# Low-rank gather turned on TensorE, base weights loaded in place, and the order of work in a batch rearranged

### What does this kernel compute?

```python
# layer 0: x = x + ffn0(cond0(x))
Bx = einsum('bni,bri->bnr', x, B0[ids0]);  c = einsum('bnr,bor->bno', Bx, A0[ids0])
H = c @ W.T + b;  z = c @ A
weights = gate(H[:, odd tokens, :8], z[:, odd tokens] @ LiMEs.T)   # scaled by global maxima, softmax, top 2, sigmoid
x = x + H + ((z * repeat(weights @ LiMEs, 2)) @ Bmat) * 0.5
# layer 1: x = x + ffn1(cond1(x))
y = x @ base_weight.T + base_bias + (x @ A1[ids1].T) @ B1[ids1].T
a_s = max(|y|, axis=-1) / 127;  a = clip(round(y / a_s)).astype(int8)
x = x + (a @ weight8.T) * a_s * weight_scale
```

### What does the change do?

The adapter rows A1 come in whole rows of 1024 values, half of them from SyncE's queue and half from GpSimd's, and TensorE turns them by eight transposes where they were gathered transposed. The base weights Wb get a tile of their own, where their low part is then written in place, and no ring of five staging buffers. The load and the store of a sequence are cut into halves, each with a semaphore of its own, and issued at other places of SyncE's queue. In a batch, the even projection and the low-rank work follow later, the update of x moves from the first to the second half of tile t + 1, and the last two int8 groups move to the end of the batch; the other engines' orders follow. Tile 1 uses the two accumulator banks for y. The warm-up has 70 transposes for 28, ScalarE does a first copy early, and some small tiles lie elsewhere in SBUF.

```diff
-WST = 5
-WARM_UP = 28
+WARM_UP = 70
...
+        a1_rows = at("a1_rows", 176, [P, D])
...
-        wst = [at(f"wst{s}", kb, [P, 2, HALF]) for s, kb in enumerate((176, 180, 184, 96, 100))]
...
+        wb_raw = at("wb_raw", 32, [P, KC, D])
...
+        def y_bank(t, half):
+
+            return acc[half] if t == 1 else pY[half]
...
-            sp.dma_start(a0_raw[:, :, :, :], A0).then_inc(a0_in, 16)
             sp.dma_start(b0_raw[:, :, :, :], B0).then_inc(b0_in, 16)
             for b in range(2):
                 sp.dma_start(odd_piece(b), x[b, :, 1]).then_inc(xo_in[b], 16)
             sp.wait_ge(ids_in, 16)
-            for b in range(NB):
+            for b in range(KH):
                 adapter = sp.value_load(ids_s[0:1, NB + b:NB + b + 1], min_val=0, max_val=NA1 - 1)
-                sp.dma_start(a1_raw[:, b, :, :], A1[bass.ds(adapter, 1)].rearrange("a p k r -> p (a k) r")
+                sp.dma_start(a1_rows[b * RK:(b + 1) * RK, :], A1[bass.ds(adapter, 1)].rearrange("a r d -> (a r) d")
                              ).then_inc(a1_in[b], 16)
+            sp.dma_start(a0_raw[:, :, :, :], A0).then_inc(a0_in, 16)
+            sp.dma_start(early_s[:, :], early).then_inc(early_in, 16)
...
-            def load_wb(i):
+            for i in range(2 * KH):
                 half, pair = divmod(i, KH)
-                wait_from(sp, wb_split, i - WST + 1)
-                sp.dma_start(wst[i % WST][:, :, :], Wb[half, :, 2 * pair:2 * pair + 2, :]).then_inc(wb_in[i % WST], 16)
+                rows = slice(2 * pair, 2 * pair + 2)
+                sp.dma_start(wb_raw[:, rows, half * HALF:(half + 1) * HALF], Wb[half, :, rows, :]).then_inc(wb_in[i], 16)
...
-            def load_x(b):
-                sp.dma_start(xr[b % 3][:, :, :, :], x[b]).then_inc(xm_in[b % 3], 16)
+            def load_x(b, part_of):
+                rows = slice(part_of * KH, (part_of + 1) * KH)
+                wait_from(sp, stored[b % 3][part_of], 16 * (b // 3))
+                sp.dma_start(xr[b % 3][:, :, rows, :], x[b, :, :, rows]).then_inc(xm_in[b % 3], 16)
...
-            def store(b):
-                sp.wait_ge(out_ready, 4 * b + 4)
-                sp.dma_start(out[b], xr[b % 3][:, :, :, :]).then_inc(stored[b % 3], 16)
+            def store(b, part_of):
+                rows = slice(part_of * KH, (part_of + 1) * KH)
+                sp.wait_ge(out_ready, 4 * b + 2 * part_of + 2)
+                sp.dma_start(out[b, :, :, rows], xr[b % 3][:, :, rows, :]).then_inc(stored[b % 3][part_of], 16)
 
             load_r1(1)
             sp.wait_ge(w8_conv, KC)
-            load_x(2)
+            load_x(2, 0)
+            load_x(2, 1)
             for b in range(NB):
+                if b >= 1:
+                    store(b - 1, 0)
+                    if b + 2 < NB:
+                        load_x(b + 2, 0)
+                if b + 2 < NB:
+                    load_r1(b + 2)
                 if b < LAST:
                     load_lora(b + 1)
-                if b + 2 < NB:
-                    load_r1(b + 2)
                 if b >= 1:
-                    store(b - 1)
+                    store(b - 1, 1)
                     if b + 2 < NB:
-                        sp.wait_ge(stored[(b - 1) % 3], 16 * ((b - 1) // 3 + 1))
-                        load_x(b + 2)
+                        load_x(b + 2, 1)
...
+            for b in range(KH, NB):
+                adapter = pool.value_load(ids_s[0:1, NB + b:NB + b + 1], min_val=0, max_val=NA1 - 1)
+                pool.dma_start(a1_rows[b * RK:(b + 1) * RK, :], A1[bass.ds(adapter, 1)].rearrange("a r d -> (a r) d")
+                               ).then_inc(a1_in[b], 16)
+            nc.gpsimd.memset(lora_r[:, :].bitcast(F32), 0.0).then_inc(lora_zero, 1)
...
                 if b < LAST:
-                    low_of_x1(2 * b + 2, 0)
-                    low_of_x1(2 * b + 2, 1)
+                    for t in range(2 * b + 2, 2 * b + 4):
+                        low_of_x1(t, 0)
+                        low_of_x1(t, 1)
                 if b >= 1:
                     add_out(b - 1, 2)
                     add_out(b - 1, 3)
-                if b < LAST:
-                    low_of_x1(2 * b + 3, 0)
-                    low_of_x1(2 * b + 3, 1)
...
-            act.dma_start(early_s[:, :], early).then_inc(early_in, 16)
+            act.wait_ge(masks, 6)
+            nc.scalar.copy(first_act[:, :], ident[:, 0:1])
...
+                integer_of(t)
+                copy_at(t)
+                if b < LAST:
                     factor_of_c(b + 1)
                     high_of_c(b + 1)
                     if b + 2 < NB:
                         mask_weights(b + 2)
-                integer_of(t)
-                copy_at(t)
-                if b < LAST:
...
+            for part_of in range(2):
+                ks = slice(part_of * KH, (part_of + 1) * KH)
+                dve.wait_ge(a1_turned, part_of + 1)
+                nc.vector.tensor_copy(bt[:, ks, :, RK:2 * RK], pG[part_of][:, :].rearrange("p (k b r) -> p k b r", k=KH, b=NB)
+                                      ).then_inc(a1_picked, 1)
...
                 t = 2 * b
-                if b < LAST:
-                    make_c(b + 1)
-                    low_of_c(b + 1)
                 quantise(t)
                 if b >= 1:
                     scale_out(b - 1, 0)
                     scale_out(b - 1, 1)
                 if b < LAST:
+                    make_c(b + 1)
+                    low_of_c(b + 1)
                     low_of_h(b + 1)
                     for c in range(4):
                         make_x1(b + 1, c)
+                quantise(t + 1)
                 if b >= 1:
                     scale_out(b - 1, 2)
                     scale_out(b - 1, 3)
-                quantise(t + 1)
...
+            for b in range(NB):
+                pe.wait_ge(a1_in[b], 16)
+            for k in range(KC):
+                last = nc.tensor.transpose(pG[k // KH][:, (k % KH) * P:(k % KH + 1) * P], a1_rows[:, k * P:(k + 1) * P], ident[:, :])
+                if k % KH == KH - 1:
+                    last.then_inc(a1_turned, 1)
...
             def bank_free(t, half):
                 if t == 0:
                     pe.wait_ge(u_split, half + 1)
+                elif t == 1:
+                    pe.wait_ge(ut_copied, half + 1)
+                elif t == 2:
+                    pe.wait_ge(quant_ready, half + 1)
                 else:
                     pe.wait_ge(quant_ready, 2 * (t - 1) + half + 1)
...
+                bank_free(t, 1)
+                product(t, 1, range(KC))
+                lora_b(t, 1)
                 if b < LAST:
                     project_even(b + 1)
-                bank_free(t, 1)
-                product(t, 1, range(0, 4))
-                if b < LAST:
-                    low_rank(b + 1)
-                    mixing(b + 1)
-                product(t, 1, range(4, KC))
-                lora_b(t, 1)
                 if b >= 1:
                     by_w8(b - 1, 0)
                     by_w8(b - 1, 1)
                 bank_free(t + 1, 0)
                 product(t + 1, 0, range(0, 2))
                 transpose_a(t)
+                product(t + 1, 0, range(2, 4))
+                if b < LAST:
+                    low_rank(b + 1)
+                    mixing(b + 1)
+                product(t + 1, 0, range(4, KC))
+                lora_b(t + 1, 0)
+                bank_free(t + 1, 1)
+                product(t + 1, 1, range(0, 2))
                 if b < LAST:
                     lora_a(b + 1)
-                product(t + 1, 0, range(2, 4))
+                product(t + 1, 1, range(2, 4))
                 if b < LAST:
                     update(b + 1, 0)
                     update(b + 1, 1)
-                product(t + 1, 0, range(4, 6))
+                product(t + 1, 1, range(4, 6))
                 if b < LAST:
                     update(b + 1, 2)
                     update(b + 1, 3)
-                product(t + 1, 0, range(6, KC))
-                lora_b(t + 1, 0)
+                product(t + 1, 1, range(6, KC))
+                lora_b(t + 1, 1)
                 if b >= 1:
                     by_w8(b - 1, 2)
                     by_w8(b - 1, 3)
-                bank_free(t + 1, 1)
-                product(t + 1, 1, range(KC))
-                lora_b(t + 1, 1)
...
-        "A1": adapters(given["L1_cond_lora_A_w"].transpose(0, 2, 1)),
+        "A1": given["L1_cond_lora_A_w"],
```

More of the change, by code:

```diff
@@ L122, in ffn_kernel @@
         qu_s = at("qu_s", 76, [P, P])
+        hs = at("hs", 76.5, [P, NB, NE])
+        logit = at("logit", 76.75, [P, NB, NE])
+        prob = at("prob", 77, [P, NB, NE])
+        gate = at("gate", 77.25, [P, NB, NE])
+        top8 = at("top8", 77.5, [P, NB, NE])
+        expand = at("expand", 77.75, [NM, NL])
+        amax = at("amax", 78, [P, 2])
+        gmax = at("gmax", 78.03125, [P, 2])
+        ginv = at("ginv", 78.0625, [P, 2])
+        stat = at("stat", 78.09375, [P, NB])
+        part = at("part", 78.125, [P, 4], I32)
```

(78 more changed lines are left out.)

38 lines of the change are left out of this document (3 added, 35 removed).

### What does the profiler show before the change?

One profiled execution on the slowest core, in us unless ns is written; L12 is line 12 of the kernel. 1 busy time (PEld: TensorE's weight loads), 2 busy tenths in 40 slices (PEclk: granted clock), 3 DMA queues, 4 the chain that ended last, 5 costly groups with the idle time before them and its releaser, 6 DMA issues.

```text
span 408.0 us, 5577 instructions
## 1 busy us (share of the span) xinstructions
PE 348.9 (86%) x2189; PEld 277.9 (68%) x2189; DVE 143.2 (35%) x322; ACT 90.8 (22%) x173; POOL 100.9 (25%) x100
## 2 busy tenths in 40 slices
PE   5399988778999759996799759977999779979994
PEld 4175456567788647875588648865788658868884
DVE  5325164653153303522054205340253205422244
ACT  0421172422223111312032202301131203220211
POOL 4500012364013400360024200440036002430225
PEclk9586999899999998999699989998899889999998
DMA  7999315320200160006100340016000520030022
GB/s 234 279 409 408 119 42 175 122 80 27 38 0 2 27 218 2 0 2 178 66 2 1 92 154 0 2 18 228 0 2 0 148 98 0 2 122 2 0 104 103
DMA packets 10143, 35.73 MB, mean 88 GB/s; under 512 B 1941, under 2 KB 3221, under 8 KB 8327
## 3 DMA queue, kind: packets, MB, share of 16 engines
q1 hardware_dynamic: 9330, 34.09, 25.2%
q10 hardware_dynamic: 532, 0.77, 0.7%
q0 software_dynamic: 256, 0.52, 0.5%
HBM read 23.84 MB, written 8.39 MB: 79 GB/s over the span
## 4 chain that ended last, share of the span: by engine, by line
PE 74%; DMA 15%; SPq 5%; DVE 3%; ACT 1%; issue 1%; POOLq 0%; POOL 0%; DVEq 0%
PE pY L905 14%; PE pY L906 13%; PE pY L907 13%; PE acc L949 12%; DMA xr<-in_x_dram 6%; DMA out_dram<-xr 5%; SPq L211 4%; PE pY L806 4%; DMA a_raw<-in_A_dram 3%; PE pG L881 2%; PE pG L882 2%; PE pY L921 1%; PE acc L776 1%; PE pG L776 1%; PE pT L933 1%; PE pY L823 1%
## 5 line engine op out<-in xcount | busy, mean ns | idle before, releaser
L905 PE MATMUL pY<-wb_hi,x1h 128*128 128x512 f32 x256 | 110.7, 432 | 20.8 <-DVE quant L703 17.3
L906 PE MATMUL pY<-wb_lo,x1h 128*128 128x512 f32 x256 | 105.0, 410 | 0.0
L907 PE MATMUL pY<-wb_hi,x1h 128*128 128x512 f32 x256 | 104.7, 409 | 0.0
L345 POOL TENSOR_TENSOR xr<-scaled,xr 128x512 f32<-128x512 f32 x28 | 35.6, 1283 | 194.2 <-DVE scaled L714 194.2
L905 PEld LDWEIGHTS pY<-wb_hi,x1h 128*128 128x128 f32 x256 | 51.2, 200 | 36.3 <-DVE quant L703 20.7
L907 PEld LDWEIGHTS pY<-wb_hi,x1h 128*128 128x128 f32 x256 | 51.0, 199 | 12.1
L338 POOL TENSOR_TENSOR x1h<-xr,x1h 128x512 fp32r<-128x512 f32 x32 | 41.3, 1301 | 69.8 <-ACT x1h L466 69.8
L906 PEld LDWEIGHTS pY<-wb_lo,x1h 128*128 128x128 f32 x256 | 51.1, 200 | 8.8
L949 PE MATMUL acc<-a_t,w_t 128*128 128x256 bf16 x448 | 51.4, 273 | 0.0
L949 PEld LDWEIGHTS acc<-a_t,w_t 128*128 128x128 bf16 x448 | 42.7, 98 | 8.4 <-issue 3.7
L493 ACT ACTIVATE a_bf<-quant 128x512 bf16<-128x512 f32 x32 | 19.7, 630 | 122.1 <-DVE quant L703 122.1
(11 more groups left out here) (148 smaller groups left out, 312.3 us busy)
## 6 DMA issues: line engine op xcount, KB each, us to landing
out_dram<-xr SPq DMA_DIRECT2D x7, 1024.0 KB, 4.2
xr<-in_x_dram SPq DMA_DIRECT2D x6, 1024.0 KB, 4.8
w_t<-in_W_dram SPq DMA_DIRECT2D x8, 512.0 KB, 16.0
wst<-in_Wb_dram SPq DMA_DIRECT2D x8, 512.0 KB, 15.9
xst<-in_x_dram SPq DMA_DIRECT2D x6, 512.0 KB, 9.4
xr<-in_x_dram SPq DMA_DIRECT2D x4, 512.0 KB, 11.5
lora_r<-b SPq DMA_DIRECT2D x24, 64.0 KB, 2.3
r<-ub SPq DMA_DIRECT2D x21, 64.0 KB, 2.4
```

What stands on the lines that cost most here:

```text
L345: nc.gpsimd.tensor_tensor(view, scaled[:, mp % 2, :].rearrange("p (m j n) -> p m j n", m=2, j=2), view, ALU.add).then_inc(out_ready, 1)
L905: nc.tensor.matmul(pY[half][:, :], hi, wb_hi[:, k, cols], start=(k == 0), stop=False)
L906: nc.tensor.matmul(pY[half][:, :], hi, wb_lo[:, k, cols], start=False, stop=False)
L907: nc.tensor.matmul(pY[half][:, :], lo, wb_hi[:, k, cols], start=False, stop=False)
```

### What were the times without the change?

| | |
|---|---|
| median of 3 runs | 412.64 us (408.2 to 413.58) |
| profiled execution, own time | 409.69 us |
| its span in the trace | 408.0 us |
| mean granted TensorE clock | 0.935 of full |
| busy: TensorE, VectorE, ScalarE, GpSimd | 348.9, 143.2, 90.8, 100.9 us |
| share of the chain that ended last: TensorE, DMA, issue on SyncE's queue | 74%, 15%, 5% |
| store of a sequence (1024 KB), issue to landing | 4.2 us |
| load of a sequence (1024 KB), issue to landing | 4.8 us |

### Faster or slower?

Change in run time: -10.5%.

The changed kernel took 367.63 us (median of 4 runs, 366.13 to 369.62) against 411.14 us for the kernel before in the same series; the ratio is 0.8947, with a 95% interval of 0.8866 to 0.9028. The profiled execution's span fell from 408.0 to 367.9 us, TensorE's busy time from 348.9 to 340.9 us, and the mean granted TensorE clock rose from 0.935 to 0.968. These are the largest waits of TensorE after the change (total us, times, longest us); they answer to the earlier trace rows.

The account below looks back on a forecast made before the run. The prediction took TensorE, busy 86% of the span, as the bound, its waits deciding; -40 (batches 2 to 6), -2 (batch 7), -3 (batch 0), -4 (prologue), +1 (tail) made -48 from 412.6, or 365 us, 8 in 10 between 355 and 379.

Parts of the forecast that it names:

- A batch falls to 36.3 us: Batch loop: without the load and quant waits, batches 2 to 6 fall from 44.2 to 36.3 us each, -40 us.
- The clock behind a wait: Batch loop: some slower clock after idle time, within the difference between batches of 36.3 and 44.2 us; no size given.
- The second half of the load is there before it is wanted, by little: Batch loop: second half lands 14 us after the end of the batch and is wanted after 16, no wait.
- the strongest rival: Batch loop: second half of store and load stays on the path; 4 us per batch return twice, about 405; no chance given.
- The cut transfers as what frees the load: Batch loop: first halves of store and load move into the batch, projection some 6 us plus 3.5 us later; load wait 17.8 us.
- The prologue gets 4 us shorter: Ahead of batch 0: whole-row gather shortens the 9.7 us adapter wait, clock up earlier despite added transposes, -4 us.
- Batch 0 gets 3 us shorter: Batch 0: accumulators used as banks remove two quant waits, but the transposes are met earlier, -3 us.
- 2.5 us where 1 was named: Last stage: batch 7 loses one quant wait, -2 us, and the tail carries two more scalings, +1 us.
- the forecast of 48 us: Whole kernel: the terms for prologue, batches and tail together, -48 us from 412.6, or 365 us.

### Why was the prediction right in its sum and wrong in two of its steps?

**The main cause.** The kernel got faster since two waits of TensorE in the batch loop went. Before, TensorE waited in each of five batches for the load of a sequence (17.8 us in all) and at the end of the batches for the quantised values (quant) that free its PSUM banks (17.3 us in 8 places; two of them belong to batch 0 and the start of batch 1). After the change neither is in the list of its waits. Each half was shown by itself. With the last two int8 groups of a batch (the int8 pair) put back from its end to between the halves of a tile, the quant wait was there again, 14.8 us in six places, and the kernel took 396.5 us, not 367.6. So VectorE's new order, which was left in, does not remove this wait by itself; whether the pair would do so in the old order was not tried. With only the even projection put back, the load wait was there again, 19.1 us in five places, and the kernel took 394.8 us in its one run. In batches 2 to 6 the account closes: the kernel before had 17.8 us of load wait, 10.7 us of quant wait and 15.1 us more busy time of TensorE (193.4 against 178.3) for the same work, 43.6 us in all, which is the measured difference of that stage.

**A batch falls to 36.3 us: right, and sized a little short.** The prediction took batch 1 of the kernel before, 36.3 us from its first product to its end, as what a batch costs without waits, and gave 40 us for five batches. A batch took 35.66 us and the five gave 43.6. The batch that served as the measure had a granted clock of 1.00 as well, so its 0.6 us more are not clock. With only the new queue of cut transfers put into the kernel before, a batch at 1.00 was busy for 36.29 us too, so these 0.6 us go with the old order of the work. Some 0.3 of them come with the quant wait itself, as a batch at 1.00 was busy for 36.0 us with only the int8 pair put back; what costs the rest stays open.

**The clock behind a wait: named, not priced.** The prediction spoke of some slower clock after idle time and left it inside the difference of two batches, with no term of its own. TensorE's busy time gave 15.1 of the 43.6 us. Five batches at the 36.28 us that the kernel before was busy for at a clock of 1.00 make 181.4 us, and it was busy for 193.4; so some 12 us are clock by this estimate, over a quarter of the loop's gain, and 3 us are the 0.6 us a batch of the step above. The granted clock of batches 2 to 6 was 0.92 to 0.96 before and 1.00 after. With the int8 pair back the waits came to 17.4 us more, and the busy time rose by 9.6 us as well: behind a wait of 2.48 us the 512-column matmuls started 0.43 us apart, where they otherwise start 0.23 us apart, in a stretch of some 3.5 us with a granted clock of 0.50, the lower of the two levels, 1.2 of 2.4 GHz. The Trainium skill, page "TensorE: Matmul & The Clock Gate", section "HAM oscillation — how this bites in real kernels", describes a kernel that waits for data in each iteration and starts each iteration with a slow clock. The traces agree for most batches: 0.92 to 0.96 granted with the waits of the kernel before, 1.00 in every one from batch 1 on in the changed kernel; but with the quant wait alone, two batches of five kept 1.00.

**The second half of the load is there before it is wanted, by little: right.** The prediction estimated 14 us after the end of a batch for its arrival and 16 for the need. The trace has about 14.5 and 15.5 (156.0 and 156.94 against 141.42). So the strongest rival, that this half stays on the path and the time is about 405 us, was kept off by one us of slack.

**The cut transfers as what frees the load: only half of it.** The prediction credited the earlier, halved transfers and the later projection together. Each is enough in its place. With whole transfers in the old queue order put back into the changed kernel it took 369.4 us, within the interval of the change, and waited 1.3 us once. With the new queue alone in the kernel before, the load wait fell from 17.8 to 1.0 us and the time to 389.1 us. The two remedies do not add up. The new order on VectorE and GpSimd, in which the last two int8 groups are scaled and added behind the end of a batch, makes the second half of the store later: 6.5 us behind that end, against 1.8 us with the queue change alone, and 6.4 us with the int8 pair alone put back on TensorE. So in the changed kernel the later projection is needed for the load.

**The prologue gets 4 us shorter: wrong, it got 3.8 us longer.** This is the first step that failed. The prediction counted the 9.7 us wait for the adapters as what would shrink, with a clock that is up earlier. The clock was up more (0.89 granted over this stage, 0.83 before). The wait did shrink, to 1.8 us for the rows and 3.4 us for the copies, but the projections of the odd tokens began at 18.42 us, not earlier than the 17.32 before: 70 warm-up transposes filled the time to 12.2 us, the rows were turned at 14 us, and VectorE, in its order, first copied A0, which the change loads later (8.4 us to landing, then the copies). Then came a wait that the diff holds and the prediction passed over: the bias tiles now lie under ub, so that ScalarE copies u into ub only when both bias rows have been moved, and these moves are issued behind 4 MB of Wb. In the changed kernel ub was written at 51.45 us, against 45.19 before. With the bias split moved ahead of GpSimd's all-reduce and VectorE copying the turned rows ahead of A0, ub was written at 51.01 us, hardly earlier, and the kernel took 368.6 us. With the moves issued ahead of Wb in addition, it was written at 46.14 us, the wait of TensorE for u (2.9 us in the changed kernel) was gone, and the first product started at 61.1 us, not 63.9. That is still not the 4 us of the prediction: there the projections waited 3.2 us for loads of x, the last of which landed at 27.9 us, where it had landed at 28.0 in the kernel before. By these traces the wait for the adapters had partly covered loads that land no sooner now. The Trainium skill, page "DMA: Bandwidth & Descriptors", section "Queues, rings and completion order", says that on each DMA engine the descriptors of a ring are taken in order. The traces agree: the second bias row, a move of 4 KB, landed at 51.37 us in the changed kernel and at 50.92 with those two orders alone changed, 8.9 us after its issue there, each time 0.3 us behind the last load of Wb.

**Batch 0 gets 3 us shorter: wrong, it got 2.3 us longer.** The second failed step. The prediction let the accumulators serve as banks and so remove two quant waits. They did, 2.24 us within batch 0 and 2.15 us at the start of batch 1. But TensorE then met the transposes of the quantised tile before ScalarE had made its values (1.61 and 1.98 us of new wait at the same two places), and the wait for the low part of Wb was 3.32 us against 2.75, so that within batch 0 nothing was gained. The 2.3 us are clock: 0.88 granted over batch 0, where the kernel before had 0.96. The same batch took 40.3 us at 0.96 with the transfers put back whole and in the old order of the queue, and 40.3 us at 0.96 with only the two orders of the prologue changed, which is 0.3 us less than the 40.6 before and not 3; in both, batch 1 took 36.2 to 36.3 us at 0.95 in return, where the changed kernel had 34.6 at 1.00. Why the slow stretch falls into the one batch or the other stays open; with the wait for u removed from the prologue batch 0 had 0.88 again, so that wait alone does not decide it.

**The sum.** The prediction gave 365 us within 355 to 379, and 367.6 was measured. The two failed steps cost 13 us against it (7.8 in the prologue, 5.3 in batch 0), and the loop gave back more than was priced: 3.6 us in batches 2 to 6 and, with batch 1 and the last stage taken together, 2.5 us where 1 was named. So in the spans of the profiled executions, 40.1 us apart, the forecast of 48 us missed by 8; in the medians, 43.5 us apart, it missed by less, since the profiled execution of the changed kernel was its slowest (369.62 us). The loop's gain was reasoned out; that the sum came within 3 us is partly luck.

### What carries over to other kernels?

A wait of TensorE in a loop is worth its length and, where one follows, the slow stretch behind it; here some 12 of the loop's 43.6 us were clock, so price a wait with the busy time of the batches that lack it beside those that have it. Put work that does not need the freed banks at the place where they are freed, and then check what that work's own output, a store or a load behind it, is now late for. When a diff moves a tile onto another tile's place, look for the new wait that comes with it, and for what is ahead of that transfer in its queue.

### What did the runs show of the hardware?

The all-reduce on GpSimd is in the trace with 0.37 us, but the next instruction on that engine started 7.2 us after it:

```profile
36.59 0.37 POOL L343 PARTITION_ALL_REDUCE gmax<-amax  x1 [18.39 <-DVE amax L608]
44.17 2.34 POOL L345 TENSOR_TENSOR bb_lo<-bb_in,bb_hi 1x1024 fp32r<-1x1024 f32 x1 [7.21 <-issue]
```

Work that stands behind such an instruction in GpSimd's order is later than the row suggests. And the same wait does not always bring the slow stretch: with the last two int8 groups put back between the halves of a tile, batches 2 to 6 each began with a wait of about 2.5 us; three of them took 40.0 us at a granted clock of 0.96, and two took 38.4 us at 1.00.
